# A two-layer transformer kernel: the softmax maximum as three rows of the score product, and a third slot for stacked queries and keys

## The edit

The maxima's three bf16 parts become rows 96 to 98 of the stacked queries, and rows 96 to 98 of the stacked keys hold -1. So one product of 99 rows takes the place of the two of 96 and 66 rows. Three transfers for each batch bring the parts from `mT` (48 rows) to the rows of the queries. Stacked queries and keys have three slots in place of two, and a part of the stacking of batch b+2 is placed in batch b. A transposed score job uses the banks 0, 1 or 2, 3 in turn, in place of 0, 1 or 1, 2; `pv` always uses bank 4, in place of 3 and 4. The modulation's results are spread over all 128 partitions by four column groups. GpSimd writes the -1 rows at the start, and again between the layers.

```diff
@@ plan, beside
+        if b + 2 < B:
+            after_next[11:16] = [q0[:1], q0[1:], k0, [0, 1], q1[:1] + [2, 3]]
+        if b + 1 < B and b > 0:
+            following[0:13] = [q1[1:], k1, [4], [5], [6], [7], [8], [], [9], [], [10, 11], [], ["mT"]]
+        elif b == 0 and L == 1:
+            following[0:13] = [q0[:1], q0[1:], k0, q1[:1] + [0], q1[1:] + [1], k1 + [2], [3, 4], [5, 6], [7, 8],
+                               [9, 10], [11], [], ["mT"]]
...
@@ plan, attention
-                job("T", L, b, u, banks=[u % 2, u % 2 + 1])
+                job("T", L, b, u, banks=[u % 2 * 2, u % 2 * 2 + 1])
...
-                job("pv", L, b2, q2, banks=[3 + q2 // 2])
+                job("pv", L, b2, q2, banks=[4])
...
-                if u == 1 and b > 0:
+                if u == 2 and b > 0:
                     job("op", L, b - 1)
@@ build
+        def stacked(L, b):
+            return (L * B + b) % 3
+        def keys_of(L, b, h, rows=NPART * HD):
+            g = h * NKV[L] // NH
+            return kT[stacked(L, b)][g // 8][0:rows, g % 8, :]
@@ sync
+            def move_maxima(L, b):
+                after(sp, "mT", (L, b))
+                for part in range(3):
+                    sp.dma_start(qT[stacked(L, b)][NPART * HD + part:NPART * HD + part + 1, :, :],
+                                 mT[NH * part:NH * (part + 1), slot(L, b), :]).then_inc(max_rows_landed, 16)
...
             save_gates(0)
             spread_gates(0)
+            move_maxima(0, 0)
             save_gates(1)
             after_pe(sp, "mt", (1, 1))
             load("wgu0", wgu0)
             load("wd0", wd0)
+            for b in range(1, B):
+                move_maxima(0, b)
+            move_maxima(1, 0)
@@ tensor, mod
-                        last = mm(pb[0:B, :], scT[:, L, c, :], wmod[:, L, c, i * 512:(i + 1) * 512],
-                                  start=c == 0, stop=c == DC - 1)
+                        for j in range(4):
+                            last = mm(pb[MW * j:MW * (j + 1), 0:P], scT[:, L, c, :],
+                                      wmod[:, L, c, i * 512 + j * P:i * 512 + (j + 1) * P],
+                                      start=c == 0, stop=c == DC - 1, skip_group_check=True)
@@ tensor, T
                     if u == 0:
-                        need(pe, "maskT", "msel")
-                        after(pe, "mT", (L, b))
+                        need(pe, "maskT")
+                        pe.wait_ge(max_rows_landed, 48 * (L * B + b + 1))
+                        pe.wait_ge(key_ones_ready, 3 if L == 0 else 6 if b == 0 else 9)
...
-                            mm(o, kT[0:NPART * HD, slot(L, b), h * NKV[L] // NH, kc * P:(kc + 1) * P],
-                               qT[0:NPART * HD, slot(L, b), h, S - nq:S], start=False, stop=False,
-                               skip_group_check=True)
-                            last = mm(o, small["msel"][:, h, :], mT[:, slot(L, b), S - nq:S],
-                                      start=False, stop=i == 1, skip_group_check=True)
+                            last = mm(o, keys_of(L, b, h, XROWS)[:, kc * P:(kc + 1) * P],
+                                      qT[stacked(L, b)][0:XROWS, h, S - nq:S], start=False, stop=i == 1,
+                                      skip_group_check=True)
@@ vector, mod
-                    vec.tensor_copy(modr[L][0:B, i * 512:(i + 1) * 512], pb[0:B, :]).then_inc(done[kind], 1)
+                    vec.tensor_copy(modr[L][:, i, :], pb[:, 0:P]).then_inc(done[kind], 1)
@@ gpsimd
+            def key_ones(q, half, heads):
+                gp.memset(kT[q][half][NPART * HD:XROWS, heads, :], -1.0).then_inc(key_ones_ready, 1)
...
+            for q in range(3):
+                key_ones(q, 0, slice(0, NKV[0]))
+            key_ones(1, 0, slice(NKV[0], 8))
+            key_ones(1, 1, slice(0, 8))
+            key_ones(2, 1, slice(0, 8))
```

More of the change, by code:

```diff
@@ L50 @@
 KROWS = 66
+MROWS = 3 * NH
+XROWS = NPART * HD + 3
 E = 8
@@ L66 @@
 NMX = NH // 4 + NH // 2
+MW = 32
 EPS = 1e-5
@@ L138, in beside @@
     def beside(L, b, u, first):
[L140 to L150, removed]
+        k0, k1 = ([("stk", j, i) for i in range(-(-NKV[L] // 8))] for j in range(TB))
+        q0, q1 = ([("stq", j, i) for i in range(2)] for j in range(TB))
+        following, after_next = [[] for _ in range(2 * NH // 2)], [[] for _ in range(2 * NH // 2)]
+        if b + 2 < B:
[5 more added lines that the diff above has]
+                               [9, 10], [11], [], ["mT"]]
+        elif b == 0:
+            following[2:13] = [q0[:1], q0[1:] + k0, q1[:1] + [0], q1[1:] + [1, 2], k1 + [3], [4, 5], [6, 7], [8, 9],
+                               [10, 11], [], ["mT"]]
+        at = 2 * u + 1 - first
+        for ahead, steps in ((1, following), (2, after_next)):
+            for step in steps[at]:
                 if step == "mT":
-                    job("mT", L, b + 1)
+                    job("mT", L, b + ahead)
                 elif isinstance(step, int):
-                    maxima(L, b + 1, step, step + 1)
+                    maxima(L, b + ahead, step, step + 1)
                 else:
                     kind, j, i = step
-                    job(kind, L, b + 1, j, i)
-            if b > 0 and (u, first) == (0, False):
-                values(L, b + 1)
+                    job(kind, L, b + ahead, j, i)
+        if b + 1 < B and b > 0 and (u, first) == (0, False):
+            values(L, b + 1)
         if b + 2 < B:
@@ L164, in beside @@
                 norm(L, ATT, b + 2)
-            if (u, first) == (2, False):
+            if (u, first) == (2, True):
                 job("xT", L, ATT, b + 2)
-            if (u, first) in ((3, True), (6, False)):
-                queries(L, b + 2, u // 6)
+            if (u, first) in ((2, False), (4, False)):
+                queries(L, b + 2, u // 4)
         if L == 1 and b in (1, 2) and first and u < 6:
@@ L434 @@
     ("identb", (P, P), BF16), ("maskT", (P, P), BF16), ("maskQ", (P, P), BF16),
-    ("msel", (KROWS, NH, P), BF16), ("wsel0", (KROWS, HC0, P), BF16),
+    ("wsel0", (KROWS, HC0, P), BF16),
     ("ranks", (P, E + E * E + NBLK + 2), F32), ("slots", (P, 2 * P + 2 + 2 * NT * NVAL), BF16),
@@ L482, in build @@
         modT = sb("modT", [P, 2, 8, B], F32)
-        scT = sb("silu_cT", [P, 2, DC, B], F32)
+        scT = sb("silu_cT", [P, 2, DC, MW], F32)
         stats = sb("stats", [P, TB, 6], F32)
@@ L618, in build @@
         late_pr, at = carve(arena, TB * NH * (P + QW), (2, 3 * S))
-        one_half, _ = carve(arena, at, (2, QW))
+        one_half, at = carve(arena, at, (2, QW))
+        late_k, at = carve(arena, at, (NH // 2, S), BF16)
+        assert at <= 2 * TB * NH * P
+        late_q, at = carve(arena, TB * NH * QW, (NH, S), BF16)
+        early_k, at = carve(arena, at, (NH // 2, S), BF16)
+        assert at <= TB * NH * P
         at = 2 * TB * NH * P
@@ L623, in build @@
         kT, at = carve(arena, at, (2, NH, S), BF16)
+        qT = [qT[:, 0, :, :], qT[:, 1, :, :], late_q]
+        kT = [[kT[:, q, 0:NH // 2, :], kT[:, q, NH // 2:NH, :]] for q in range(2)] + [[early_k, late_k]]
         pr_at = at
@@ L634, in build @@
         small["wqkv1"], at = carve(arena, at, (DC, QKV[1]))
-        for name in ("msel", "wsel0", "rope", "maskT", "maskQ"):
+        for name in ("wsel0", "rope", "maskT", "maskQ"):
             (rows, *shape), dt = next((s, d) for n, s, d in INPUTS if n == name)
@@ L643, in build @@
         mT, at = carve(arena, at, (2, S), BF16)
-        mT = mT[0:KROWS]
-        gate4, at = carve(arena, at, (2, 2, D))
-        gate4 = gate4[0:B]
+        mT = mT[0:MROWS]
+        gate4, at = carve(arena, at, (2, 2, P))
         small["wo1"], at = carve(arena, at, (DC, D))
@@ L651, in build @@
         wmod, at = carve(wreg, 0, (2, DC, 6 * D))
-        modr = [carve(wreg, at + w, (6 * D,))[0] for w in (0, 6 * D)]
+        modr = [carve(wreg, at + w, (3, P))[0] for w in (0, 3 * P)]
         kt_at = qk_at + NH * S
@@ L711, in build @@
         rows_zeroed = sem("rows_zeroed")
+        max_rows_landed, key_ones_ready = sem("max_rows_landed"), sem("key_ones_ready")
+        columns_zeroed = sem("columns_zeroed")
         roped = sem("roped")
@@ L875, in _ @@
                 load_wmod(1, i)
-            for name in ("maskQ", "msel", "maskT", "wo0", "wr0", "iota", "wsel0"):
+            for name in ("maskQ", "maskT", "wo0", "wr0", "iota", "wsel0"):
                 load_small(name)
@@ L882, in save_gates @@
                 sp.wait_ge(gates_ready, L + 1)
-                sp.dma_start(gates_dram[L].rearrange("g b d -> b g d"), gate4[:, L, :, :]).then_inc(gates_saved, 16)
+                for half in range(2):
+                    for c in range(DC):
+                        rows = MW * (2 * half + c)
+                        sp.dma_start(gates_dram[L, half, :, c * P:(c + 1) * P],
+                                     gate4[rows:rows + B, L, half, :]).then_inc(gates_saved, 16)
             def spread_gates(L):
```

(51 more changed lines are left out.)

## The program it belongs to

```python
mod = (_silu(L0_c) @ L0_wmod).reshape(L0_c.shape[0], 6, 1, -1)
sa, ca, ga, sb, cb, gb = (mod[:, 0], ..., mod[:, 5])
ga = (2 * (ga >= 0) - 1) * jnp.maximum(jnp.abs(ga), 0.25)
h = _layernorm(x, axis=-1) * (1 + ca) + sa
x = x + ga * _L0_attn_ref(h, ...)
...
# _L0_attn_ref
q = apply_rope(q, cos, sin)
k = apply_rope(k, cos, sin)
k_ctx = jnp.repeat(k, rep, axis=1)
logits = jnp.einsum('bhqd,bhkd->bhqk', q, k_ctx) / math.sqrt(dk)
logits = logits + mask[None, None]
probs = jax.nn.softmax(logits, axis=-1)
out = jnp.einsum('bhqk,bhkd->bhqd', probs, v_ctx)
```

## The kernel as it stood

| what | time |
|---|---|
| median of 3 runs | 707.49 us |
| the profiled execution | 707.01 us |
| its span in the trace | 705.2 us |
| PE, DVE, ACT, POOL busy in the span | 635.5, 486.2, 350.0, 288.0 us |
| layer 0 attention, 80 to 140 us: PE busy in each 20 us | 17.64, 18.86, 15.95 us |
| the same stretches: DVE | 13.77, 11.93, 11.43 us |
| the same stretches: ACT | 6.72, 11.05, 6.90 us |
| layer 1 attention, 380 to 440 us: PE busy in each 20 us | 16.19, 18.86, 17.79 us |
| the same stretches: DVE | 13.60, 11.41, 12.09 us |
| the same stretches: ACT | 12.02, 11.46, 9.76 us |
| first and last transposed score job (L1037) of both layers | 39.8 and 456.5 us |
| start: a modulation job's products (x4), VectorE's copy of 4x512 | 1.88, 0.67 us |
| start: POOL's memset of 128x512 f32; its idle time before the first copies | 0.53, 5.17 us |

### One profiled run, no edit

One profiled execution on the slowest core, in us unless ns is written; L12 is line 12 of the kernel. 1 busy time (PEld: TensorE's weight loads), 2 busy tenths in 40 slices (PEclk: granted clock), 3 DMA queues, 4 the chain that ended last, 5 costly groups with the idle time before them and its releaser, 6 DMA issues.

```text
span 705.2 us, 13635 instructions
## 1 busy us (share of the span) xinstructions
PE 635.5 (90%) x5008; PEld 516.9 (73%) x5008; DVE 486.2 (69%) x948; ACT 350.0 (50%) x613; POOL 288.0 (41%) x356
## 2 busy tenths in 40 slices
PE   7978989879999989999889798889897999999994
PEld 4456757658888767787758476677776899999994
DVE  3787676477665678567666756665795788888883
ACT  2343624345554443743718374434563556665652
POOL 2341220015444266334314342010255677777743
PEclk9989999989999999999989999999998999999998
DMA  8517000000000000000520000039565766776750
GB/s 294 155 46 331 2 2 1 2 1 2 1 1 0 1 1 1 1 1 0 198 88 17 1 17 1 17 110 374 197 210 212 248 198 187 183 197 198 202 129 6
DMA packets 22643, 67.61 MB, mean 96 GB/s; under 512 B 4782, under 2 KB 9278, under 8 KB 22066
## 3 DMA queue, kind: packets, MB, share of 16 engines
q0 software_dynamic: 9952, 31.01, 15.3%
q1 hardware_dynamic: 12626, 35.72, 14.4%
HBM read 50.97 MB, written 16.66 MB: 96 GB/s over the span
## 4 chain that ended last, share of the span: by engine, by line
PE 35%; DVE 17%; DMA 5%; issue 4%; ACT 4%; POOL 1%; SPq 0%; POOLq 0%; DVEq 0%; ACTq 0%
PE psum L1201 10%; PE psum L1099 4%; DVE gate_up L1805 3%; PE psum L1174 3%; PE psum L1064 3%; DMA lora_rows_dram<-lora_rows_out 3%; PE psum L985 2%; PE psum L1116 2%; DVE hidden_split L1821 2%; DVE lora_b_split L1782 1%; PE psum L994 1%; DVE arena L1598 1%; ACT arena L1229 1%; PE psum L1073 1%; PE psum L1206 1%
## 5 line engine op out<-in xcount | busy, mean ns | idle before, releaser
L1099 PE MATMUL psum<-hT_split,wgu_split 128*128 128x512 f32 x408 | 103.2, 403 | 1.6 <-issue 1.3
L1311 ACT ACTIVATE arena<-psum 128x768 f32<-128x768 f32 x64 | 51.8, 809 | 77.1 <-PE psum L1046 76.9
L1099 PEld LDWEIGHTS psum<-hT_split,wgu_split 128*128 128x128 f32 x408 | 76.1, 192 | 17.9 <-issue 2.4
L1229 ACT ACTIVATE arena<-psum 96x1024 bf16<-96x1024 bf16 (+4 forms) x80 | 62.6, 810 | 38.7 <-PE psum L985 24.6
L1930 POOL TENSOR_TENSOR wgu_split<-expert_weights,wgu_split 128x512 fp32r<-128x512 f32 (+1 forms) x34 | 43.8, 1290 | 91.3 <-ACT wgu_split L1347 91.3
L1201 PE MATMUL psum<-down_wide_high,hidden_split 128*128 128x320 f32 x322 | 74.8, 319 | 0.2 <-DVE hidden_split L1821 0.2
L1577 DVE TENSOR_REDUCE arena<-psum 128x2 f32<-128x512 f32 (+1 forms) x96 | 60.9, 679 | 19.3 <-PE psum L1013 19.1
L1116 PE MATMUL psum<-wd_split,hidden_split 128*128 128x256 f32 (+1 forms) x408 | 59.6, 296 | 1.0 <-DVE hidden_split L1695 1.0
L1064 PE MATMUL psum<-arena 128*32 128x256 f32 (+1 forms) x1024 | 50.6, 340 | 5.7 <-ACT arena L1311 5.7
L1903 POOL COPY arena<-arena 128x512 bf16<-128x512 bf16 x16 | 9.9, 618 | 111.9 <-DVE arena L1571 111.9
L1116 PEld LDWEIGHTS psum<-wd_split,hidden_split 128*128 128x128 f32 (+1 forms) x408 | 53.1, 191 | 2.8 <-issue 2.0
(11 more groups left out here) (217 smaller groups left out, 1520.0 us busy)
## 6 DMA issues: line engine op xcount, KB each, us to landing
expert_weights<-in_wgu SPq DMA_DIRECT2D x1, 4224.0 KB, 13.6
lora_rows_dram<-lora_rows_out SPq DMA_DIRECT2D x8, 512.0 KB, 5.2
lora_b<-in_wb SPq DMA_DIRECT2D x8, 448.0 KB, 4.4
gate_rows_dram<-base_rows_out SPq DMA_DIRECT2D x8, 448.0 KB, 4.9
up_rows_dram<-base_rows_out SPq DMA_DIRECT2D x7, 448.0 KB, 2.9
expert_weights<-in_wmod SPq DMA_DIRECT2D x6, 512.0 KB, 7.1
expert_weights<-in_wd SPq DMA_DIRECT2D x1, 2176.0 KB, 18.4
expert_weights<-in_wbase SPq DMA_DIRECT2D x1, 1792.0 KB, 10.1
```

Of the source, the lines that this page charges most:

```text
L1099: last = mm(pb, wgs[:, n % 2, w, c, int(kind == "u"), :], hTs[:, d, c, :], start=t == 0, stop=t == len(terms) - 1)
L1229: nc.scalar.activation(dst, src, ACT.Copy).then_inc(done[kind], 1)
L1311: nc.scalar.activation(pr[n % 4], src, ACT.Exp, scale=SCALE).then_inc(done[kind], 1)
```

## A guess before measuring

It took TensorE, busy 16 to 19 of each 20 us, as nearest its limit in the attention stages. Sum: 707.5 - 21 - 3 - 2 + 4 + 2 + 2 = 689.5, near 690 us; range 679 to 701.

## Timing with the edit

New time over old: 1.0347, so slower.

The changed kernel takes 731.63 us (median of 4 runs, 730.45 to 733.03) where the kernel before takes 706.89 us. The ratio is 1.0347, with a 95% interval of 1.031 to 1.0385: the change makes the kernel 24.7 us slower.

What follows compares the result with a forecast made beforehand.

Steps and rivals of the forecast that it cites:

- What the change takes off TensorE there should shorten the stage: In the two attention stages, work taken off TensorE, busy 16 to 19 of each 20 us, shortens the stage.
- 21 us for the selecting products: In attention, removing the 256 products that select a head's maximum saves 0.33 us per two-head unit, 21 us over 64 units.
- Units that follow each other no longer share a score bank: In attention, the mask product stops waiting for the exponential of the unit ahead: 3 us won of 12.3 us.
- The waits for the row maxima ... grow: In attention, waits for the row maxima, already 19.3 us, grow when TensorE runs ahead: 4 us given back.
- stacking two batches ahead spreads the load: In attention, stacking two batches ahead spreads the waits for the row maxima; counted within the 4 us given back.
- The memsets, 2 us: At the start, memsets of the key rows stand ahead of batch 1's inverse deviation, which VectorE awaits: 2 us given back.
- The transfers, 2 us for the first batch: The first batch's maxima go through transfers before its first score product: about 2 us lost; later batches have two units' lead.
- The modulation, 2 us won: At the start, modulation products run in four column groups and VectorE copies 128 columns instead of 512: 2 us won.

## Afterwards

### Why the prediction was wrong

It forecast 690 us (679 to 701) and a kernel that is faster by over 0.5% with a chance of 0.90. The measured time is 731.63 us against 706.89 us.

The main cause of the outcome: the change moved VectorE's rotation of the second tile of batch b+2 ahead of the last row maxima of batch b+1. TensorE, which runs through one fixed list, waits at the transposes of the maxima for 31.0 us in all (0.7 us before), and 21.7 us of that lie at the four places that have this rotation ahead of them. With only that rotation and the copies behind it put back behind the maxima, TensorE's list unchanged, the waits at the four places fell to 4.8 us, the whole to 14.2 us, and the time to 713.14 us. That is 18.5 of the 24.7 us by the medians of two series, or some 16 us by their ratios to the kernel before (1.0347 and 1.0114). The same move made alone in the kernel before, together with the projection products of that tile, cost 6.1 us (3.3 to 7.4 us).

Point by point:

- **"What the change takes off TensorE there should shorten the stage", 21 us for the selecting products.** This step failed. The kernel before without these products and with nothing in their place took 700.13 us: 5.4 us less (3.4 to 7.6), not 21. The 0.11 and 0.055 us between starts were read rightly, but they are prices on an engine that never waits. A busy share of 16 to 19 of 20 us hid that the stage is a loop between engines: TensorE makes scores, VectorE reduces them, TensorE may go on. In the profiled executions TensorE's busy time fell 15.0 us and 6.2 us of that turned into idle time; 3.4 us more were waited for reductions (16.7 us against 13.3 us).
- **"Units that follow each other no longer share a score bank", 3 us won.** The 12.3 us of waits that this was counted from were misread: 10.3 us of them are waits of TensorE's weight loads, which overlap its products, and the mask products themselves waited 2.0 us. That wait is gone from the trace, and the value product's wait for exponentials rose from 5.7 to 7.2 us, as the prediction said part of it would. No run priced the banks alone.
- **"The waits for the row maxima ... grow", 4 us.** Right in kind, far too small, and read from a wrong row. The 19.3 us in the row of the reductions are VectorE's own idle time; TensorE's wait for them was 13.3 us. In the changed kernel the wait stands at the transposes and is 31.0 us. The prediction said that stacking two batches ahead spreads the load, and never compared VectorE's order: each batch has eight units of two steps, and the diff moved the second rotation from behind unit 6 to behind unit 4, the last products for the maxima from step 12 to step 10 and the transposes of the maxima from step 14 to step 12, so the split had to end sooner on TensorE's list and ended later on VectorE's.
- **The two moves don't weigh the same.** With the transposes alone put back to step 14 the kernel took 730.03 us: the wait moved on to the transfers (17.6 us) and to banks with unreduced maxima (10.8 us). So of the two, put back one at a time, the rotation on VectorE decides. The two put back together were not run.
- **The clock was left out.** In the longest wait, 7.67 us, the granted clock went to 0.50 (1.2 GHz) and stayed there for some 3 us of the work that followed: a value product of 32 instructions took 2.45 us there and 1.51 us at full clock, so this wait cost more than its length. Over the whole execution the mean granted clock fell from 0.968 to 0.936, and the 1,024 value products were busy 57.8 us instead of 50.6 us. No run priced the clock by itself.
- **The memsets, 2 us.** Right in mechanism and near in size: with them moved from the start as well as the rotation put back, the first exponential came 2.7 us earlier, at 43.4 us, and the kernel took 709.53 us (713.14 us with the rotation alone).
- **The transfers, 2 us for the first batch.** Also near: the first score product waited 3.0 us for them. Later batches waited 1.6 us in all in the changed kernel, and 17.6 us were waited for transfers, the first batch's among them, once the transposes stood one unit later.
- **The modulation, 2 us won.** The products of one job went from 1.88 to 0.85 us and VectorE's copy from 0.67 to 0.29 us; no run priced it alone.

What stays open: with rotation and memsets both put back the kernel is still 0.44% slower (0.12 to 0.75%) than the kernel before, where the products left out should have given 5.4 us, so some 8.5 us are unexplained by any run. Its trace holds 14.2 us of waits at the transposes and 3.3 us for transfers. Layer 0 is then 5.3 us faster than before and layer 1 3.4 us slower, first to last exponential. Behind the last exponential it takes 4.0 us more (249.8 us against 245.8 us), with a granted clock of 0.84 in the first 20 us of that stretch (1.00 before). Its value products are busy 59.3 us, 8.7 us more than before, at a mean granted clock of 0.946. So the lower clock is a candidate for the rest that wasn't tested. A wait of 5.1 us for reductions in layer 1, at the transposes of the normalized input, (5.4 us in one) is in the traces of the changed kernel and of each of its variants; that it comes from layer 1's own list for the first batch wasn't tested.

### What to carry to other kernels

Where engines follow one fixed list, write down for each hand-over when the producer ends and when the consumer asks, in both orders: a change that moves work on one engine must be read on the other one's list too. Price a removed instruction by leaving it out and putting nothing in its place; here that gave a quarter of what the distances between starts promised. And when the consumer is moved later without gain, look at the producer.

### What the runs showed of the hardware that wasn't expected

VectorE's rotation took longer beside GpSimd's work. At 410.97 us, in the changed kernel, the first two steps of a rotation took 0.68 and 0.41 us. At 417.93 us the same two took 1.57 and 1.35 us, while GpSimd ran two weight splits (timeline of DVE, then of POOL, after):

```profile
410.97 0.68 DVE L1602 TENSOR_TENSOR arena<-arena 128x512 f32<-128x512 f32 x1
411.57 0.41 DVE L1603 TENSOR_TENSOR arena<-arena 128x256 f32<-128x256 f32 x1
...
417.93 1.57 DVE L1602 TENSOR_TENSOR arena<-arena 128x512 f32<-128x512 f32 x1
419.43 1.35 DVE L1603 TENSOR_TENSOR arena<-arena 128x256 f32<-128x256 f32 x1
```

```profile
417.82 2.67 POOL L2008 TENSOR_TENSOR base_low<-expert_weights,base_high 128x448 fp32r<-128x448 f32 x2
```

So these two weight splits, placed beside the rotation by the list alone, added 1.8 us to VectorE's lateness ahead of the longest wait, by comparison of these rows; no run moved the splits. In the kernel before with the rotation moved early, the same first step took 1.47 us beside two such splits. The Trainium skill's page SBUF — State Buffer (SBUF: two separate sides) says that VectorE and GpSimd share a port pair which one instruction holds as an exclusive lock, for VectorE's instructions with two SBUF inputs against those of GpSimd that read SBUF; the trace agrees.

Memsets on three partitions went with longer VectorE steps too. With the -1 rows written beside the modulation's gates, two VectorE steps of 128x256 with one tensor as input took 1.58 and 1.97 us, in the timeline of DVE in the kernel that has both the rotation and the memsets moved later:

```profile
25.34 1.58 DVE L1577 TENSOR_SCALAR arena<-expert_weights 128x256 f32<-128x256 f32 x1
26.85 1.97 DVE L1578 TENSOR_SCALAR resid_tmp<-resid_tmp 128x256 f32<-128x256 f32 x1
```

In the changed kernel, with GpSimd idle there, they took 0.29 and 0.28 us. The steps just before and behind them (SCALAR_TENSOR_TENSOR of 128x256) took 0.42 and 0.43 us in both kernels. The memsets took 7.67 us for 8,192 elements of a partition on 3 partitions, 0.94 ns each, and 0.53 us for 512 on 128 partitions, 1.04 ns each: here the price went by the elements of a partition and not by the number of partitions.
